# Exponentials and dt's steps in PSUM, C rotated on GpSimd, the MLP sum placed earlier, and B and C projected once with their convolution on VectorE

**Profile.** The page is one execution under the profiler, slowest core; times in us unless marked ns, Lnnn a source line. Parts: engine busy times, 40 slices in busy tenths (PEclk is TensorE's granted clock), DMA queues, the critical chain, the costliest instruction groups (busy, mean ns, idle before and its releaser), DMA issues.

```text
span 407.0 us, 9993 instructions
## 1 busy us (share of the span) xinstructions
PE 334.8 (82%) x3962; PEld 234.9 (58%) x3962; DVE 310.3 (76%) x655; ACT 171.7 (42%) x305; POOL 147.6 (36%) x124
## 2 busy tenths in 40 slices
PE   0469289889979997989979997999799997895582
PEld 0444146577657664776567765766477655752571
DVE  2695789688968897789958896889868994888221
ACT  0307643375317714473427531771447343651020
POOL 1001077107621465107810762136610880076301
PEclk9999579999989999999989998999989998998896
DMA  7101200320023001400031002300040003000001
GB/s 192 15 0 40 64 0 2 81 52 2 27 61 73 2 0 42 108 14 0 27 84 48 2 27 62 73 2 2 26 122 11 0 27 85 23 2 26 2 2 31
DMA packets 19097, 14.86 MB, mean 36 GB/s; under 512 B 5045, under 2 KB 14826, under 8 KB 19050
## 3 DMA queue, kind: packets, MB, share of 16 engines
q1 hardware_dynamic: 16090, 13.67, 12.8%
q10 hardware_dynamic: 2960, 0.49, 0.7%
HBM read 3.67 MB, written 2.10 MB: 14 GB/s over the span
## 4 chain that ended last, share of the span: by engine, by line
DVE 47%; PE 26%; issue 11%; ACT 10%; POOL 2%; DMA 2%; SPq 1%; DVEq 1%; ACTq 0%; POOLq 0%
PE bank L1329 6%; PE bank L1420 4%; DVE h1l L723 3%; PE bank L1397 3%; DVE tmpd L614 3%; PE bank L1281 2%; DVE xd L539 2%; DVE phl L554 2%; DVE tmpc L613 2%; PE bank L1339 2%; DVE cum L586 2%; DVE ds L521 2%; DVE dacc L525 2%; DVE osb L736 2%; ACT z L970 2%
## 5 line engine op out<-in xcount | busy, mean ns | idle before, releaser
L1310 PE MATMUL bank<-h0h,W 128*128 128x512 f16 x128 | 50.3, 393 | 4.7 <-DVE h1l L723 3.2
L1160 POOL TENSOR_TENSOR btmp<-Kre,bres 128x512 f32<-128x512 f32 x8 | 8.5, 1059 | 125.5 <-DVE Kim L604 125.5
L1311 PE MATMUL bank<-h0l,W 128*128 128x512 f16 x128 | 50.1, 392 | 0.0
L1262 PE MATMUL bank<-XW,xh 128*128 128x256 f16 x256 | 49.1, 280 | 0.0
L1113 POOL TENSOR_TENSOR rstd<-vare,minus_half 128x4 f32<-128x4 f32 x8 | 8.1, 1018 | 77.0 <-DVE negmean L501 77.0
L1262 PE MATMUL bank<-XW,xl 128*128 128x256 f16 x128 | 35.7, 279 | 0.0
L1329 PE MATMUL bank<-Ure,Kre 32*128 32x128 f32 x256 | 20.3, 395 | 17.1 <-DVE o L727 12.8
L658 DVE TENSOR_TENSOR GT<-bank,const 128x512 f32<-128x512 f32 x32 | 19.9, 683 | 14.0 <-PE bank L1339 13.9
L1262 PEld LDWEIGHTS bank<-XW,xh 128*128 128x128 f16 x256 | 25.5, 100 | 7.1 <-issue 0.4
L938 ACT ACTIVATE de<-dneg 128x16 f32<-128x16 f32 x8 | 1.7, 216 | 65.2 <-DVE dneg L514 65.2
L1329 PEld LDWEIGHTS bank<-Ure,Kre 32*128 32x128 f32 x256 | 16.2, 287 | 20.6 <-issue 18.1
(11 more groups left out here) (193 smaller groups left out, 989.6 us busy)
## 6 DMA issues: line engine op xcount, KB each, us to landing
xtok<-in_x SPq DMA_DIRECT2D x8, 256.0 KB, 3.1
cres<-bc SPq DMA_DIRECT2D x32, 64.0 KB, 2.2
cims<-bc SPq DMA_DIRECT2D x32, 64.0 KB, 2.3
bres<-bc SPq DMA_DIRECT2D x32, 64.0 KB, 2.1
bims<-bc SPq DMA_DIRECT2D x32, 64.0 KB, 2.1
out<-osb SPq DMA_DIRECT2D x8, 256.0 KB, 2.3
const<-constants SPq DMA_DIRECT2D x1, 576.0 KB, 5.6
KT<-in_in_proj_w SPq DMA_DIRECT2D x1, 320.0 KB
```

The costliest lines, as they stand in the source:

```text
L1262: last = M.matmul(dst, tok(x, c, k), w[:, k, :], start=False, stop=(k == TAPS - 1 and q == 2))
L1310: M.matmul(bank[4 + f % 2][:], w, h0h[:, k, :], start=(k == 0), stop=False)
L1311: last = M.matmul(bank[4 + f % 2][:], w, h0l[:, k, :], start=False, stop=(k == MT - 1))
```

**Old kernel.**

| | before |
|---|---|
| time, median of 3 runs | 410.99 us (410.89 to 411.18) |
| the profiled execution: time, span | 410.37 us, 407.0 us |
| TensorE matmul busy, share | 334.8 us, 82% |
| VectorE busy, share | 310.3 us, 76% |
| ScalarE busy, share | 171.7 us, 42% |
| GpSimd busy, share | 147.6 us, 36% |
| chain that ended last: VectorE, TensorE, ScalarE | 47%, 26%, 10% |
| start of `o` (line 727) in two successive sequences | 204.58 us, 248.79 us |
| TensorE idle before the G products that begin at 249.86 us | 1.47 us, released by `o` |
| granted TensorE clock, 205.5 to 210.3 us, and 210.3 to 249.5 us | 0.64, 1.00 |

**Computes.**

```python
zxbcdt = x @ in_proj_w.T
dt = softplus(zxbcdt[..., -NHEADS:] + dt_bias)
conv = conv_b
for k in range(D_CONV):                       # 4 taps along the sequence
    conv = conv + xp[:, k:k + L, :] * conv_w[:, k]
xBC = silu(conv)                              # 256 columns of x, 64 of B, 64 of C
theta = clip(theta_base + tanh(x @ theta_w1) @ theta_w2, -CLIP, CLIP)
lambda_eff = lambda_base + viscosity_eta * theta ** 2
log_z = complex(-lambda_eff * dt, theta * dt)
cumlog = cumsum(log_z)                        # in chunks of the sequence
S_intra = einsum(exp(cumlog[t] - cumlog[s]) * B[s], x[s] * dt[s])   # s <= t
y = real(C * (exp(cumlog) * state + S_intra))
g = (y + x * D) * silu(z)
out = g * rsqrt(mean(g * g) + eps) * norm_w @ out_proj_w.T
```

**Modification.**

`bc_products` makes three products instead of twelve; the new `bc_taps` on VectorE sums the four taps from PSUM, and ScalarE's `silu_bc` reads that sum. The two exponentials are written to one PSUM bank, `growth`, one after the other. GpSimd turns C by the sine and cosine alone (`c_rotated`) and multiplies by B (`b_times_rotated`); VectorE then multiplies K, Q and U by `growth`. Operands of dt's steps alternate between PSUM and SBUF. `x_times_dt` and `dt_steps` stand ahead of the last two `h1_low`, and the output of the sequence before ahead of the second; `add_mlp` follows the last `h1_low` directly. TensorE's waits are moved to match, and the setup prepares fewer weights.

```diff
-        dt_in = bank[1][:, 288:288 + NCH * HEADS]
+        dt_in, dv, dneg, dsum, dq, dacc = (
+            bank[1][:, 288 + NCH * HEADS * k:288 + NCH * HEADS * (k + 1)].rearrange("p (c h) -> p c h", h=HEADS) for k in range(6))
+        lz, growth = bank[2], bank[3]
...
-                ps = dt_in.rearrange("p (c h) -> p c h", h=HEADS)
                 bias = view(dtb, 0, 128, 0, [[0, NCH], [1, HEADS]])
-                step(V.scalar_tensor_tensor(dv[:], ps, 1.0 / PS, bias, ALU.mult, ALU.add))
-                step(V.scalar_tensor_tensor(dneg[:], dv[:], -1.0, dv[:], ALU.mult, ALU.min), linked=False)
+                step(V.scalar_tensor_tensor(dv[:], dt_in, 1.0 / PS, bias, ALU.mult, ALU.add), linked=False)
+                step(V.scalar_tensor_tensor(dvs[:], dt_in, 1.0 / PS, bias, ALU.mult, ALU.add))
+                step(V.scalar_tensor_tensor(dneg[:], dv[:], -1.0, dvs[:], ALU.mult, ALU.min), linked=False)
 
             def dt_steps(n):
                 step = chain(s_dt, n)
-                step.count[0] = 2
+                step.count[0] = 3
                 v.wait_ge(a_dte.sem, a_dte.done(n))
 
-                step(V.tensor_scalar(ds[:], de[:], 2.0, None, ALU.add))
-                step(V.reciprocal(dq[:], ds[:]))
-                step(V.tensor_tensor(ds[:], de[:], dq[:], ALU.mult))
-                step(V.tensor_tensor(dq[:], ds[:], ds[:], ALU.mult))
-                step(V.tensor_scalar(dacc[:], dq[:], ATANH[-1], None, ALU.mult))
+                step(V.tensor_scalar(dsum[:], de[:], 2.0, None, ALU.add))
+                step(V.reciprocal(dq[:], dsum[:]))
+                step(V.tensor_tensor(dr[:], de[:], dq[:], ALU.mult), linked=False)
+                step(V.tensor_tensor(dsum[:], de[:], dq[:], ALU.mult))
+                step(V.tensor_tensor(dr2[:], dr[:], dsum[:], ALU.mult))
+                step(V.tensor_scalar(dacc[:], dr2[:], ATANH[-1], None, ALU.mult))
                 for term in ATANH[-2::-1]:
-                    step(V.scalar_tensor_tensor(dacc[:], dacc[:], term, dq[:], ALU.add, ALU.mult))
-                step(V.scalar_tensor_tensor(dacc[:], dacc[:], 1.0, ds[:], ALU.add, ALU.mult))
-                step(V.tensor_scalar(dv[:], dv[:], 0.0, None, ALU.max))
-                step(V.scalar_tensor_tensor(dt[:], dacc[:], 2.0, dv[:], ALU.mult, ALU.add))
+                    step(V.scalar_tensor_tensor(dacc[:], dacc[:], term, dr2[:], ALU.add, ALU.mult))
+                step(V.scalar_tensor_tensor(dacc[:], dacc[:], 1.0, dr[:], ALU.add, ALU.mult), linked=False)
+                step(V.tensor_scalar(dmax[:], dv[:], 0.0, None, ALU.max))
+                step(V.scalar_tensor_tensor(dt[:], dacc[:], 2.0, dmax[:], ALU.mult, ALU.add))
...
+            def bc_taps(n):
+                step = chain(s_conv, n)
+                if not (isinstance(n, int) and n == 0):
+                    v.wait_ge(a_bc.sem, a_bc.at(n, 0))
+                v.wait_ge(t_bc.sem, t_bc.done(n))
+                step(V.tensor_scalar(bcsum[:], bank[2][:], cw[:, 2, PAD:TAPS], None, ALU.mult))
+                for k in range(PAD - 1, -1, -1):
+                    late = PAD - k
+                    step(V.scalar_tensor_tensor(bcsum[:, late:], bank[2][:, 0:T - late], cw[:, 2, k:k + 1], bcsum[:, late:], ALU.mult, ALU.add),
+                         linked=k > 0)
...
-                if part < 2:
-                    e_and_k(n, step, part)
-                    return
-                step.count[0] = 3 * part - 2
-                if part == 2:
-                    v.wait_ge(c_in.sem, c_in.done(n))
-                    wait_past(s_u, n)
-                    rotated(step, part, Qre[:], (cres[:], ec[:]), (cims[:], es[:]), ALU.subtract, False)
+                step.count[0] = 2 * part
+                if part == 0:
+                    v.wait_ge(a_trig.sem, a_trig.done(n))
+                    v.wait_ge(a_exp.sem, a_exp.at(n, 1))
+                elif part == 1:
+                    v.wait_ge(a_exp.sem, a_exp.at(n, 2))
+                    v.wait_ge(s_rot.sem, s_rot.done(n))
                 else:
-                    rotated(step, part, Qim[:], (cres[:], es[:]), (cims[:], ec[:]), ALU.add, True)
+                    v.wait_ge(s_v.sem, s_v.done(n))
+                for dst, src in (((Kre, pcs), (Kim, psn)), ((Qre, Rre[:]), (Qim, Rim[:])), ((Ure, Ure[:]), (Uim, Uim[:])))[part]:
+                    step(V.tensor_tensor(dst[:], src, growth[:], ALU.mult), linked=False)
...
+                    bc_taps(n)
...
-                    decayed(n, 2)
+                if has_back:
+                    final(n - 1, pq, stored)
+                if has_front:
                     h1_low(n, 1)
-                    decayed(n, 3)
                 if next_loaded is not None:
                     dt_input(n + 1)
-                if has_back:
-                    final(n - 1, pq, stored)
-                if has_front:
-                    h1_low(n, 2)
-                    h1_low(n, 3)
+                if has_front:
                     x_times_dt(n, p)
                 if next_loaded is not None:
                     dt_steps(n + 1)
                 if has_front:
+                    h1_low(n, 2)
+                    decayed(n, 2)
+                    h1_low(n, 3)
                     add_mlp(n, p)
                     largest(n)
...
-                act.wait_ge(t_bc.sem, t_bc.done(n))
-                step(a_silu, A.activation(bc2[:], bank[2][:], ACT.Silu, bias=cb_col[:, 0:1], scale=1 / PS))
+                act.wait_ge(s_conv.sem, s_conv.done(n))
+                step(a_bc, A.activation(bc2[:], bcsum[:], ACT.Silu, bias=cb_col[:, 0:1], scale=1 / PS))
...
-                        step(a_exp, A.activation(E[:], cum3[:, 0, :], ACT.Exp, scale=-1.0))
+                        step(a_exp, A.activation(growth[:], cum3[:, 0, :], ACT.Exp, scale=-1.0))
...
-                step(a_exp, A.activation(E2[:], cum3[:, 0, :], ACT.Exp))
+                if fast:
+                    act.wait_ge(s_kq.sem, s_kq.at(n, 2))
+                step(a_exp, A.activation(growth[:] if fast else E2[:], cum3[:, 0, :], ACT.Exp))
...
-                    silu_bc(n, True)
                     tanh_lora(n)
                     dt_repeated(n)
+                    silu_bc(n, True)
...
+            def turned(sig, n, re, im, left):
+
+                (a, b), (c, d) = left
+                for k, (dst, f1, f2, op) in enumerate(((re, c, d, ALU.subtract), (im, d, c, ALU.add))):
+                    P.tensor_tensor(btmp[0][:], a[:], f1, ALU.mult).then_inc(sig.sem, 1)
+                    P.tensor_tensor(btmp[1][:], b[:], f2, ALU.mult).then_inc(sig.sem, 1)
+                    g.wait_ge(sig.sem, sig.at(n, 3 * k + 2))
+                    P.tensor_tensor(dst[:], btmp[0][:], btmp[1][:], op).then_inc(sig.sem, 1)
+                    g.wait_ge(sig.sem, sig.at(n, 3 * k + 3))
+
+            def c_rotated(n):
+                g.wait_ge(c_in.sem, c_in.done(n))
+                g.wait_ge(a_trig.sem, a_trig.done(n))
+                turned(s_rot, n, Rre, Rim, ((cres, cims), (pcs, psn)))
+
+            def b_times_rotated(n):
+                g.wait_ge(b_in.sem, b_in.done(n))
+                turned(s_v, n, Ure, Uim, ((bres, bims), (Rre[:], Rim[:])))
...
-                    b_and_k(n, s_kq, 0)
+                    c_rotated(n)
                 if has_back:
                     rms_of(n - 1)
                 if has_front:
+                    b_times_rotated(n)
+                    b_and_k(n, s_kq, 0)
                     b_and_k(n, s_kq, 1)
-                    u_products(n)
...
-                    pe.wait_ge(s_ph.sem, s_ph.at(n - 1, PHASE_STEPS + 1))
+                    pe.wait_ge(s_ph.sem, s_ph.at(n - 1, PHASE_STEPS + 2))
...
+            def lora1(n, fast):
                 if not (isinstance(n, int) and n == 0):
                     pe.wait_ge(a_th.sem, a_th.at(n, 0))
+                    pe.wait_ge(s_kq.sem, s_kq.at(n, 0) if fast else s_kq.done(SEQS - 1))
...
             def bc_products(n):
-                for k in range(TAPS):
-                    for q, (x, w) in enumerate(pairs(BCW)):
-                        last = M.matmul(bank[2][:], w[:, k, :], x[:, k:k + T], start=(k == 0 and q == 0),
-                                        stop=(k == TAPS - 1 and q == 2))
+                for q, (x, w) in enumerate(pairs(BCW)):
+                    last = M.matmul(bank[2][:], w[:], x[:, PAD:], start=(q == 0), stop=(q == 2))
...
-                pe.wait_ge(a_silu.sem, a_silu.at(n, 3))
+                pe.wait_ge(s_conv.sem, s_conv.done(n))
...
-                        pe.wait_ge(s_dt.sem, s_dt.at(n, 1))
-                    pe.wait_ge(s_u.sem, s_u.done(b))
+                        pe.wait_ge(s_dt.sem, s_dt.done(n))
+                    pe.wait_ge(s_kq.sem, s_kq.done(b))
```

More of the change, by code:

```diff
@@ L53 @@
 ROUND = 1.5 * 2.0 ** 23
-SETUP_PROJECTIONS = 44
-SETUP = 65
+SETUP_PROJECTIONS = 34
+SETUP = 55
 TURN = 6.2831850
@@ L159, in build @@
         XW = [sb(f"XW{k}", [128, TAPS, INNER], F16) for k in range(2)]
```

(69 more changed lines are left out.)

**After the run.** Faster: a run takes 8.8% less time than it did.

| | before | after |
|---|---|---|
| time, median | 410.94 us (410.82 to 411.18, 4 runs) | 375.68 us (373.17 to 380.39, 4 runs) |
| ratio after / before | | 0.9121, 95% interval 0.9066 to 0.9175 |
| span of the profiled execution | 407.0 us | 372.1 us |
| start of the first and of the last `o` | 73.13 and 375.63 us | 68.35 and 345.23 us |

The ratio leaves out the run of 380.39 us, which had a lower mean granted clock (0.94) than the others; without it the median is 374.61 us. The kernel is 8.8% faster; the forecast was 374 us, with 364 to 390 us as its range.

The account below looks back on a forecast made before the run. VectorE was taken to bound the kernel. Seven boundaries at 4.5 us (32 us), about 3 us in the last sequence and 2 us of setup made 411 minus 37, 374 us; range 364 to 390.

Parts of the forecast that it names:

- `o` 5.3 us earlier: MLP sum on VectorE, each sequence: limited by TensorE's MLP output, it would end near 244.2 instead of 249.5 us.
- VectorE would be free 8 us earlier: VectorE's path, each sequence: minus 4.9 us from `ec` to `dv`, 2.4 from dt's steps, 0.7 from `dneg`.
- 4.5 us for each of seven boundaries: Between sequences: seven boundaries at 4.5 us each would save 32 us in all.
- 2 us for the setup: Ahead of the sequences: the shorter setup would save 2 us.
- 3 us for the last sequence: Last sequence: would save about 3 us.
- dt's steps were to be 14 in 2.9 us: VectorE from `ds` to `o`: 14 small steps at 0.2 us instead of 5.3 us, minus 2.4 us.
- The clamp beside GpSimd: Clamp of `cum` in SBUF, now during C's rotation on GpSimd: may wait about 0.8 us.
- The four steps by which VectorE sums the taps of B and C: VectorE: they take about 2.7 us but fit its 3.2 us of waiting for the next input.
- The rival: GpSimd's products stretch to 2.1 us, K reaches TensorE some 6 us late, about 455 us; chance of slower 0.05.
- just ahead of them as forecast: GpSimd's products come to some 23 us after the sine, ending just before the G products that need them.

**Why the prediction was right.**

**The main cause.** From the clamp of the decay to the MLP sum `o` a sequence went from 26.1 to 20.9 us, by 5.2 us; the forecast had `o` 5.3 us earlier. The cause is VectorE's waiting for GpSimd. In the kernel before, products of two SBUF tiles took up to 1.6 us beside GpSimd, as this row of VectorE's timeline shows:
```profile
234.37 1.64 DVE L615 TENSOR_TENSOR Qre<-tmpc,tmpd 128x512 f32<-128x512 f32 x1
```
Products with a PSUM operand take 0.68 us in the changed kernel, and dt's 16-column steps went from 5.3 to 2.5 us. With the exponentials put back in SBUF the kernel took 392.6 us, and with dt's steps put back 407 to 417 us, against 375.7 us; dt's steps in PSUM alone took the kernel before from 409.4 to 387.4 us. So without the placement in PSUM about half of the gain, or all of it, is lost. The smaller number of operations has a share too, which no run separates: VectorE's eight operations for C's rotation took 8.1 us in one sequence of the kernel before, and the four that stand for them take 2.7; of the difference, 2.6 us were waiting, and 2.7 us are the four operations that VectorE no longer has.

The Trainium skill has the rule behind this in "SBUF — State Buffer", section "Who interferes with whom": a VectorE instruction with two SBUF inputs contends with a GpSimd instruction that reads SBUF, and the one that comes second "fully blocks". The traces agree: 1.76 us for a product beside GpSimd's work, 0.68 us with one operand in PSUM.

**TensorE as the limit.** I forecast that VectorE would be free 8 us earlier and that `o` could use 5.3 us of it, since TensorE has to make the MLP's output first. It came so: VectorE now waits 3.4 us for that output ahead of each `o`.

**The parts do not add.** I summed VectorE's savings as if each counted alone. In the kernel before, dt's steps in PSUM alone gave 387.4 us; C turned on GpSimd and the exponentials in PSUM alone 403.3 us; both together 385.7 us, hardly more than dt's steps; the MLP sum placed early alone cost 44 us (453.5 us); the single projection of B and C alone gave 0.4% (407.9 us). In the changed kernel, VectorE's old order (383.4 us) costs about 8 us and four taps on TensorE (385.1 us) about 10 us. The rotation of C frees VectorE time ahead of the third MLP tile, where VectorE would only wait for TensorE, until the new order moves work into that wait; the early sum helps only once no wait of TensorE's comes of it; and the shorter projection counts only when `o` is early, since else TensorE waits for `o` anyway.

**Terms that were mis-sized.** I took 4.5 us for each of seven boundaries between sequences; the first `o` to the last shows 302.5 less 276.9 us, 3.7 us each (4.3 us each with TensorE's loop written out, 272.1 us). I took 2 us for the setup and 3 us for the last sequence; the first `o` came 4.8 us earlier, and from the last `o` to the end it went from 31.4 to 26.9 us, by 4.5. dt's steps were to be 14 in 2.9 us; they are 13 and take 2.5. The errors cancel: 25.6 + 4.8 + 4.5 is the 34.9 us by which the span fell, against 37 forecast. That the number came within 2 us is in part luck.

**What was missing at the boundaries.**
- The clamp beside GpSimd: forecast 0.8 us more, measured 0.55 (0.98 against 0.43 us).
- The four steps by which VectorE sums the taps of B and C do not fit its wait for the next input, as I had said. They take 3.0 us instead of 2.7, and a one-column step ahead of them, which I had not counted, waits for GpSimd and takes 0.99 us. The next sequence's statistics begin behind both.
- A turn of TensorE's loop, hidden before by its wait for `o` (the middle five intervals from `o` to `o` were all 44.0 to 44.3 us there), now costs 3.4 and 1.5 us at two sequences; with the loop written out all intervals were 38.2 to 39.2 us, though the whole kernel gained only about 3 us (372.0 us). The first turn costs more, and TensorE's clock falls behind it: its idle time is 2.66 us, and the 8 us from that `o` have a granted clock of 0.79, against 2.25 us and 1.00 at the second. The Trainium skill has a mechanism for the turn in "Runtime: NRT & Kernel Launch", section "Instruction fetch mechanics": a taken branch to instructions that are not at hand waits until they are fetched. The trace agrees as far as it goes: in the 4 us around the idle 2.25 us the instruction queue moves 0.03 MB. That the fetch takes the time is not shown, only that it goes with the loop.
- A gain that I had not counted: the products G of K and U, behind TensorE's wait for `o` before, mostly ran in stretches with a granted clock of 0.64 to 0.81, and now of 1.00, but for the one behind the first turn. The chain's pieces show it, before, after, and after behind the first turn:
```profile
205.56 3.70 PE bank L1329 x64
```
```profile
231.10 2.00 PE bank L1360 x64
```
```profile
149.88 3.33 PE bank L1360 x64
```

**The rival.** I had feared most that GpSimd's longer chain would stretch and hold up TensorE. In seven of eight sequences it does not. GpSimd is busy 24.9 us of a sequence instead of 18.4; one product of twelve takes 2.1 us, the others about 1.27, and the last ends at least 1.3 us before the G products that need it, just ahead of them as forecast. In the last sequence, where TensorE has no products of a next sequence to make meanwhile, it does: ahead of the last low half of the MLP's hidden layer (`h1l`) VectorE waits 3.1 us for GpSimd's last product for U, TensorE waits 4.9 us for that, and then takes 3.4 us for the MLP's output instead of 1.8. In its last sequence the kernel before had TensorE wait 4.3 us for GpSimd too.

**What to carry to other kernels.**

Where VectorE and GpSimd work at the same time, give each VectorE operation at most one SBUF input by keeping the other operand in PSUM. An operation with one input that goes from SBUF to SBUF can wait too (the clamp 0.98 us against 0.43, the first of dt's steps 1.10): there its input or its result in PSUM helped (0.69 and 0.17 us). Small steps gain most, since each may wait for a whole GpSimd product. Then read again who waits for whom: a part that frees time pays only if the freed time lies on the path, so order and placement are tried together and not one by one. And a wait that is taken from TensorE can also give back its clock (the G products, 3.70 to 2.00 us), and uncovers what it hid, such as the turn of a loop.

**What the runs showed of the hardware that I had not expected.**

- A VectorE step of one column (128x1) with two SBUF inputs took 0.99 us beside GpSimd and 0.15 us without it: a wait of 0.84 us, where a product of 512 columns waited 1.08 (1.76 against 0.68 us).
- Idle TensorE cost twice: in the kernel before with the early sum alone, after 9.0 us in which it was busy for 1.0 us the MLP's output ran at a granted clock of 0.66 and took 3.6 us instead of 1.8.
- A turn of a loop of some 970 matrix products left TensorE idle for 2.3 and 2.7 us, and cost the kernel 1.5 and 3.4 us at the two sequences.
